# Last convolution: padded DRAM scratch, one load in long runs, shifted copies made on chip in two steps, ScalarE evicts

### What is the reference?

```python
x = x + L0(_gn(x), ...)   # layer 0: layernorm, 1x1 and 3x3 convolutions, channel attention, layernorm
x = x + L1(_gn(x), ...)   # layer 1, below

def L1(x, w_avg, b_avg, w_max, b_max, w_mix, gamma, beta):      # k = 7, pad = 3
    x_w = gelu(x.mean((2, 3)) @ w_avg.T + b_avg + x.max((2, 3)) @ w_max.T + b_max)
    xr = (x_w[:, :, None] * w_mix[None]).reshape(b, c, k, k)
    Gx = sqrt(sum(xr * xr, axis=(2, 3), keepdims=True))
    kern = gamma * (xr * Gx / (Gx.mean(axis=1, keepdims=True) + EPS)) + beta
    return depthwise_conv(x, kern, padding=3)
```

### What does the change do?

The scratch's rows get the pitch of the tile's rows, 134 words in place of 128, with x1 at word 3 of each row; nine DMAs in stage one fill the scratch with zeros, since its pads are read as well. A window of 12 channels is then one run of 12 x 134 words for each row, and the tile is laid out window, channel, word. Only the first unit still loads all four shifts (by starting the run later); the others load shift 0 alone. ScalarE writes the pads after the load has landed. Shift 1 is a flat copy moved by one word, 2 windows by ScalarE and 3 by VectorE; then VectorE copies shifts 0 and 1 (64 partitions) to shifts 2 and 3, moved by two words. ScalarE evicts the three jobs of windows 0 to 3, VectorE only the last one.

```diff
@@ -104,12 +104,17 @@
 
 FAR = SHIFTS - 1
 XS = XW + FAR - 1
+CL_XS = CL * XS
 
 XW_SLOTS = 3
 
+ACT_WINDOWS = 2
+
 UNITS_AHEAD = 1
 
-ACT_WINDOWS = WINDOWS - 1
+ZEROED_BLOCKS = 9
+ZERO_FILLS = -(-PADDED * CL_XS // (P * PX))
+assert ZERO_FILLS % ZEROED_BLOCKS == 0
 COLS = P // QUAD
 
 UC = 12
...
@@ -149,7 +155,8 @@
             return ctx.enter_context(nc.semaphore(name))
 
         v_dram = nc.dram_tensor("v_scratch", (C, HW), F32, kind="Internal").ap()
-        x1_dram = nc.dram_tensor("x1_scratch", (PADDED, CL, W), F32, kind="Internal").ap()
+        x1_flat = nc.dram_tensor("x1_scratch", (ZERO_FILLS * P * PX,), F32, kind="Internal").ap()
+        x1_dram = x1_flat[0:PADDED * CL * XS].rearrange("(y c w) -> y c w", c=CL, w=XS)[:, :, PAD:PAD + W]
 
         ps = ctx.enter_context(nc.psum_tensor("ps", [P, 8, 512], F32))
 
...
@@ -253,7 +260,7 @@
         o = max(o, o_tail_end)
         attn, o = carve(o, G, PAIR)
         rk_row, o = carve(o, G, PAIR)
-        xw1, o_taps = carve(o_acc, UC, WINDOWS, XS)
+        xw1, o_taps = carve(o_acc, WINDOWS, UC, XS)
         taps, o_taps_end = carve(o_taps, CL, STEPS, OUT_Y)
         o_pass2_end = max(o, o_taps_end)
         assert o_pass2_end <= o_end_acc
...
@@ -415,15 +428,14 @@
 
 
         def copies_of(u):
-            return range(SHIFTS) if u < UNITS_AHEAD else (0, FAR)
-
-        def loads_of(u, copies):
-
-            first = copies if u % XW_SLOTS < UNITS_AHEAD else 1
-            return WINDOWS * (first + u // XW_SLOTS)
-
-        def width_of(u, r):
-            return XS if r == 0 and u >= UNITS_AHEAD else XW
+            return range(SHIFTS) if u < UNITS_AHEAD else (0,)
+
+        def loads_of(u):
+
+            return sum(WINDOWS * len(copies_of(e)) for e in range(u % XW_SLOTS, u + 1, XW_SLOTS))
+
+        def width_of(u):
+            return XW if u < UNITS_AHEAD else XS
 
         def banks_of(b, e):
             return ps[:, JB * (b % JOB_SETS):JB * (b % JOB_SETS) + e, 0:CL * STEPS].rearrange("p j n -> p n j")
@@ -504,6 +516,13 @@
                 sp.wait_ge(pool_step, pool_count(i, c))
                 store_v(i, POOL_CHUNKS[c] // 3)
 
+            def zero_x1(b):
+
+                n = ZERO_FILLS // ZEROED_BLOCKS
+                sp.wait_ge(const_set, 6)
+                sp.dma_start(x1_flat[n * b * P * PX:n * (b + 1) * P * PX].rearrange("(n p w) -> p n w", n=n, p=P),
+                             zeros.unsqueeze(1).broadcast_to([P, n, PX])).then_inc(x1_zeroed, 16)
+
             for i in range(NB):
                 if i != 0:
                     store_chunk(i - 1, 2)
@@ -513,6 +532,8 @@
 
                     sp.wait_ge(u_ready, i * U_TILES + U_TILES)
                     sp.dma_start(xin[:, i % 2], xr[:, :, (i + 2) * PX:(i + 3) * PX]).then_inc(x_in[i % 2], 16)
+                if 1 <= i <= ZEROED_BLOCKS:
+                    zero_x1(i - 1)
             store_chunk(NB - 1, 2)
 
             sp.wait_ge(tail_tap, 5 * M9)
@@ -537,6 +558,7 @@
             for g in range(G):
                 sp.wait_ge(v_stored[g], 16 * NB)
             sp.wait_ge(tail_stored, 16 * G)
+            sp.wait_ge(x1_zeroed, 16 * ZEROED_BLOCKS)
             for T in range(V_SLOTS):
                 load_v2(T)
             for dst, src in ((wT[:, 0], w_avg), (wT[:, 1], w_max), (wmx, w_mix_ch), (betam, betam_in), (wmk, wmk_in),
@@ -546,10 +568,10 @@
             def load_windows(u, v):
 
                 for r in copies_of(u):
-                    sp.dma_start(xw[u % XW_SLOTS][WIN_Y * r:WIN_Y * (r + 1), :, v, PAD - r:PAD - r + W],
-                                 x1_dram[OUT_Y * v:OUT_Y * v + WIN_Y, UC * u:UC * (u + 1)]
-                                 ).then_inc((far_in if r else base_in)[u % XW_SLOTS], 16)
-
+                    first = (OUT_Y * v * CL + UC * u) * XS + r
+                    rows = x1_flat[first:first + WIN_Y * CL * XS].rearrange("(y n) -> y n", y=WIN_Y)
+                    sp.dma_start(xw[u % XW_SLOTS][WIN_Y * r:WIN_Y * (r + 1), v].rearrange("p c w -> p (c w)"),
+                                 rows[:, 0:UC * XS]).then_inc(base_in[u % XW_SLOTS], 16)
 
             for T in range(T2 + 3):
                 if T + V_SLOTS < T2:
...
@@ -934,29 +959,34 @@
 
 
             def fill_pads(u):
+                act.wait_ge(base_in[u % XW_SLOTS], 16 * loads_of(u))
                 for r in copies_of(u):
                     rows = slice(WIN_Y * r, WIN_Y * (r + 1))
-                    for lo, hi in ((0, PAD - r), (PAD - r + W, width_of(u, r))):
+                    for lo, hi in ((0, PAD - r), (PAD - r + W, width_of(u))):
                         if hi > lo:
                             ins = A(xw[u % XW_SLOTS][rows, :, :, lo:hi],
-                                    chb[rows, 1, UC * u:UC * (u + 1)].unsqueeze(2).unsqueeze(3).broadcast_to([WIN_Y, UC, WINDOWS, hi - lo]),
+                                    chb[rows, 1, UC * u:UC * (u + 1)].unsqueeze(1).unsqueeze(3).broadcast_to([WIN_Y, WINDOWS, UC, hi - lo]),
                                     ACT.Copy)
                 ins.then_inc(pads_filled, 1)
 
-            def shift(u, r, windows):
-
-                act.wait_ge(base_in[u % XW_SLOTS], 16 * loads_of(u, 1))
+            def shift(u):
+
+                src = xw_flat[u % XW_SLOTS]
                 act.wait_ge(pads_filled, u + 1)
-                A(xw[u % XW_SLOTS][WIN_Y * r:WIN_Y * (r + 1), :, windows, 0:XW],
-                  xw[u % XW_SLOTS][0:WIN_Y, :, windows, r:r + XW], ACT.Copy).then_inc(act_shifted, 1)
-
-            act.wait_ge(mean_row_ready, 1)
-            for u in range(2):
-                fill_pads(u)
+                A(src[WIN_Y:2 * WIN_Y, 0:ACT_WORDS], src[0:WIN_Y, 1:ACT_WORDS + 1], ACT.Copy).then_inc(act_near, 1)
+
+            def copy_job(u, q):
+                g, nth = divmod(u, STORE_UNITS)
+                n = JOBS * u + q
+                act.wait_ge(job_done, n + 1)
+                A(og[:, g % 2, 0:NY, QC * nth + q], ps[:, n % BANKS, :].rearrange("p (v w) -> p v w", w=W),
+                  ACT.Identity, bias=row_const[:, QC * u + q:QC * u + q + 1]).then_inc(job_copied, 1)
 
             act.wait_ge(wnorm_done, G + 1)
             act.wait_ge(gate_in, 1)
             A(l1v[:, 4], l1v[:, 3], ACT.Gelu, bias=zero1[:, 0:1]).then_inc(gelu_done, 1)
+            act.wait_ge(mean_row_ready, 1)
+            fill_pads(0)
 
 
             for b in range(1, W_JOBS, 2):
@@ -966,21 +996,25 @@
                   banks_of(b, e), ACT.Copy).then_inc(w_copied[1], 1)
 
 
-            act.wait_ge(w_copied[0], (W_JOBS + 1) // 2)
-            act.wait_ge(w_copied[1], W_JOBS // 2)
-            act.wait_ge(x1_padded, 16 * 2 * LG)
-            fill_pads(2)
-            for u in range(UNITS_AHEAD, NU):
-                if XW_SLOTS <= u + 1 < NU:
-
-                    act.wait_ge(job_done, JOBS * (u + 2 - XW_SLOTS))
-                    fill_pads(u + 1)
-                shift(u, 2, slice(0, ACT_WINDOWS))
+            fill_pads(1)
+            shift(1)
+            act.wait_ge(row_const_set, 1)
+            for u in range(NU):
+                g = u // STORE_UNITS
+                if u % STORE_UNITS == 0 and g >= 2:
+
+                    act.wait_ge(og_stored[g % 2], 16 * COLS * (WINDOWS - POOL_STORES) * (g // 2))
+                    act.wait_ge(og_pool_stored[g % 2], 16 * COLS * POOL_STORES * (g // 2))
+                for q in range(QC):
+                    copy_job(u, q)
+                if u + 2 < NU:
+                    fill_pads(u + 2)
+                    shift(u + 2)
 
         @block.tensor
         def _(pe):
             mm = pe.matmul
-            pe.wait_ge(const_set, 5)
+            pe.wait_ge(const_set, 6)
             pe.wait_ge(wraw_scaled, 1)
 
             for m in range(G):
@@ -1271,17 +1305,19 @@
 
 
             for u in range(NU):
-                pe.wait_ge(base_in[u % XW_SLOTS], 16 * loads_of(u, 1))
-                pe.wait_ge(far_in[u % XW_SLOTS], 16 * loads_of(u, FAR))
                 pe.wait_ge(pads_filled, u + 1)
                 if u >= UNITS_AHEAD:
-                    pe.wait_ge(act_shifted, u + 1 - UNITS_AHEAD)
-                    pe.wait_ge(dve_shifted, u + 1 - UNITS_AHEAD)
+                    pe.wait_ge(act_near, u + 1 - UNITS_AHEAD)
+                    pe.wait_ge(dve_near, u + 1 - UNITS_AHEAD)
+                    pe.wait_ge(far_shifted, u + 1 - UNITS_AHEAD)
                 for q in range(JOBS):
                     n = JOBS * u + q
                     if n >= BANKS:
 
-                        pe.wait_ge(job_copied, n - BANKS + 1)
+                        if q < QC:
+                            pe.wait_ge(job_copied, QC * (u - BANKS // JOBS) + q + 1)
+                        else:
+                            pe.wait_ge(last_copied, u - BANKS // JOBS + 1)
                     for t in range(QC if q == QC else 1):
                         for h in range(STEPS):
                             for c in range(COLS):
@@ -1289,10 +1325,10 @@
                                 x_cols = slice(SHIFTS * h, SHIFTS * h + W)
```

(67 more changed lines are left out.)

### What did one profiled run look like?

One profiled execution on the slowest core, in us unless ns is written; L12 is line 12 of the kernel. 1 busy time (PEld: TensorE's weight loads), 2 busy tenths in 40 slices (PEclk: granted clock), 3 DMA queues, 4 the chain that ended last, 5 costly groups with the idle time before them and its releaser, 6 DMA issues.

```text
span 1823.2 us, 35077 instructions; the slowest of 8 cores (1788.0 to 1823.2 us)
## 1 busy us (share of the span) xinstructions
PE 1495.0 (82%) x14225; PEld 822.1 (45%) x14225; DVE 1472.1 (81%) x1507; ACT 1337.2 (73%) x1882; POOL 1147.5 (63%) x533
## 2 busy tenths in 40 slices
PE   0279999989899999898899999998588888576655
PEld 0244445445445544454455444544455555342222
DVE  5839978798897898898978978989559988957664
ACT  0037968789798797797897977979578987645552
POOL 2017967678797797787877967979147776703221
PEclk9569878899999999999999999999799998868887
DMA  9921110101102101112011011000499999679996
GB/s 305 328 59 38 40 58 24 47 31 52 59 24 59 47 24 59 41 42 59 24 59 47 36 47 49 34 24 24 118 235 256 265 257 239 164 145 230 230 230 146
DMA packets 159685, 194.03 MB, mean 106 GB/s; under 512 B 9628, under 2 KB 117260, under 8 KB 156196
## 3 DMA queue, kind: packets, MB, share of 16 engines
q1 hardware_dynamic: 156644, 186.98, 38.9%
q0 software_dynamic: 2880, 4.80, 0.9%
HBM read 140.62 MB, written 51.12 MB: 105 GB/s over the span
## 4 chain that ended last, share of the span: by engine, by line
DVE 31%; ACT 21%; PE 21%; DMA 9%; issue 9%; SPq 4%; POOL 4%; ACTq 0%; POOLq 0%; DVEq 0%
DVE ps L1388 14%; PE ps L1037 11%; ACT arena L755 8%; DMA arena<-in_x 5%; POOL arena L652 3%; ACT arena L730 3%; DVE arena L1368 3%; SPq L549 2%; PE ps L1296 2%; DMA arena<-x_scratch 2%; ACT arena L779 2%; DVE arena L1503 2%; DVE arena L1499 2%; ACT ps L740 2%; DVE arena L1487 2%
## 5 line engine op out<-in xcount | busy, mean ns | idle before, releaser
L652 POOL TENSOR_TENSOR arena<-arena 128x1024 f32<-128x1024 f32 (+1 forms) x384 | 901.8, 2352 | 257.4 <-ACT arena L755 215.1
L1388 DVE SCALAR_TENSOR_TENSOR ps<-arena,dw,ps 128x1024 f32<-128x1024 f32 (+1 forms) x672 | 821.1, 1274 | 164.7 <-ACT ps L740 161.1
L1037 PE MATMUL ps<-arena 128*128 128x512 f32 x1728 | 838.5, 628 | 0.7 <-ACT arena L730 0.5
L1037 PEld LDWEIGHTS ps<-arena 128*128 128x128 f32 x1728 | 325.5, 200 | 335.8 <-issue 327.6
L755 ACT ACTIVATE arena<-arena,dw 128x1024 f32<-128x1024 f32 (+1 forms) x432 | 473.7, 1143 | 0.9 <-POOL arena L652 0.9
L730 ACT ACTIVATE arena<-ps,bias_u 128x512 f32<-128x512 f32 x288 | 197.0, 684 | 153.2 <-PE ps L1037 152.7
L1296 PE MATMUL ps<-arena 128*26 128x128 f32 (+1 forms) x1536 | 124.4, 484 | 58.9 <-ACT arena L950 57.2
L441 POOL DMA_DIRECT2D out<-arena x60 | 40.1, 677 | 186.0 <-DVE arena L1637 186.0
L1049 PEld LDWEIGHTS ps<-ident,arena 128*128 128x128 f32 x762 | 93.6, 144 | 138.3 <-issue 64.0
L1049 PE MATMUL ps<-ident,arena 128*128 128x128 f32 x762 | 120.3, 283 | 30.1 <-DVE arena L1368 19.3
L673 POOL TENSOR_TENSOR arena<-arena 128x1024 f32<-128x1024 f32 x32 | 78.1, 2441 | 99.0 <-ACT arena L884 70.9
(11 more groups left out here) (169 smaller groups left out, 1580.5 us busy)
## 6 DMA issues: line engine op xcount, KB each, us to landing
arena<-x_scratch SPq DMA_DIRECT2D x170, 192.0 KB, 6.6
arena<-in_x SPq DMA_DIRECT2D x24, 1024.0 KB, 11.3
arena<-in_x SPq DMA_DIRECT2D x16, 1536.0 KB, 9.5
arena<-in_x SPq DMA_DIRECT2D x32, 768.0 KB, 7.9
arena<-v_scratch SPq DMA_DIRECT2D x32, 768.0 KB, 8.0
v_scratch<-arena SPq DMA_DIRECT2D x45, 512.0 KB, 2.9
x_scratch<-arena SPq DMA_DIRECT2D x32, 256.0 KB, 4.3
out<-arena SPq DMA_DIRECT2D x68, 78.0 KB
```

Source lines behind the costliest of these rows:

```text
L652: nc.gpsimd.tensor_tensor(acc, acc if z > 1 else part(e - 1), part(e), ALU.add).then_inc(pool_step, 1)
L1037: ins = mm(ps[:, 4 + t % 2, :], wc[:, k, P * m:P * (m + 1)], xin[:, odd, k, TILE * j:TILE * (j + 1)], start=(k == 0), stop=(k == G - 1))
L1388: V.scalar_tensor_tensor(out=dst if last else acc, in0=ubuf[:, m, r0 + dy:r1 + dy, dx:dx + W], scalar=dw[:, m, 3 * dy + dx:3 * dy + dx + 1 ...
```

### How fast was the old version?

| what | before |
|---|---|
| time, median of 3 runs | 1824.29 us (1821.22 to 1824.31) |
| profiled execution: time, span of its slowest core | 1825.09 us, 1823.2 us |
| PE, DVE, ACT, POOL busy, share of the span | 82%, 81%, 73%, 63% |
| DMA, whole span | 159685 packets, 194.03 MB; under 2 KB 117260 of them |
| first slice of 45.6 us (input in long runs) | DMA 9 tenths busy, 305 GB/s |
| 1320 to 1560 us, second pass | DMA share 0.9 to 1.1, 190 to 264 GB/s |
| 1600 to 1823 us, convolution | 82810 packets, 44.04 MB, 82792 of them under 8 KB, 81232 under 2 KB |
| final matmul ends, last instruction ends | 1811.3 us, 1823.2 us |

### What did the forecast say?

Transfers were taken to bound the convolution's units. A 48 us gain, less some 8 us kept back and 2 us in the second pass, gave 1824 - 38 = 1786 us, between 1765 and 1812 in 8 of 10 cases.

### Faster or slower?

The kernel now needs 2.2% more time.

The kernel became slower: 1865.05 us (median) after, 1822.76 us before, a ratio of 1.0224 with a 95% interval of 1.0197 to 1.0251.

A forecast was written before the change was run, and what follows sets the result against it.

The forecast's parts named there:

- What bounds the convolution: Convolution: transfers pace its 16 units, one every 12.2 us, with the DMA engines full at 230 GB/s.
- The engines' terms: Convolution, per unit: VectorE about 8 us, ScalarE under 6, TensorE 8.2; the engines become the limit, 8.8 us a unit.
- The net gain of the stage: Convolution: 14 units x (12.2 - 8.8) = 48 us, less some 8 us for first units, end and imperfect overlap.
- The zero fills: Stage one: the fills of the scratch lie where the DMA engines are idle; no cost was put in the sum.
- the second pass may lose 2 us to the new row pitch: Second pass: the scratch's new row pitch may cost 2 us.
- The way to the other side: Second pass: x1's 512-byte stores at odd addresses, if doubled in cost, add up to 50 us, giving 1836 us; slower 0.08.

The follow-up runs named there:

- the dense one: The change, with x1's stores sent to a second DRAM tensor of gapless, aligned 512-byte rows, against the kernel before: 1762.35 and 1780.33 us, ratio 0.9724.

### Why was the prediction wrong?

The kernel took 1865.05 us where 1786 was forecast, and the main cause is this: x1's stores to the DRAM scratch, 24576 packets of 512 bytes a core (32 issues of 256 KB and 32 of 128 KB), start at addresses that are not multiples of 32 bytes once the rows have a pitch of 536 bytes with x1 at byte 12. The second pass, in which the DMA engines were already full, grew by 74 us (244.7 to 319.1, median of the cores), more than the 48 us that the convolution gained. With the same change and the stores sent to aligned rows of another tensor the kernel ran at 0.972 of the time before, about what the forecast had for the whole change (0.979), and the pass took 243.9 us. With the rows of that tensor moved by 12 bytes and nothing else it took 1898.22 us and the pass 361.1 us. With the pitch and start of the change alone, put into the kernel before, it took 1938.85 us and the pass 365.0 us.

- **What bounds the convolution** was said to be the transfers, a unit every 12.2 us at a full 230 GB/s. Right: with 1.82 MB a unit in place of 2.75 the units come every 8.28 us, and ScalarE's waits for loads fell from 71.5 us in 13 units to 10.8 us in 15.
- **The engines' terms** of the convolution were right: near copy 2.66 us (said 2.6), far copy 4.34 (4.3), ScalarE's share 2.89 (2.8). The unit was put at 8.8 us and took 8.28, of which VectorE works 7.56 (its two copies and one eviction). TensorE works 6.7 us of it (said 8.2), at a mean granted clock of 0.93 from 1750 to 1823 us; in the same stretch before, at 0.76, a unit took it 6.7 to 9.6 us. The net gain of the stage, put at 40 us (48 less 8), is 48.
- **The zero fills** were said to be free in stage one. Right: the second pass starts at 1303.7 us on core 2, 1304.7 before. Other cores start near 1325 us, in the trace before (four of them) and in the one after (six). In the two runs with the fills and with starts at 32 or 64 bytes all eight start between 1304.0 and 1315.0, and in the kernel before with the new pitch, which has no fills, between 1306.6 and 1313.2.
- **The step that failed: "the second pass may lose 2 us to the new row pitch."** It lost 74 us. The pitch itself is not what cost: rows of 576 bytes with starts at 32 or 64 bytes took 248.4 and 247.4 us. The price of a packet had been carried over from aligned stores, and the trace of the kernel before shows no odd one.
- **The way to the other side** was named: stores to odd starts, in a pass with full DMA engines, 1836 us if each cost double. The mechanism was this one, and its price too low. An estimate: each of the 16 DMA engines takes 24576 / 16 = 1536 of the packets; 74 us / 1536 = 48 ns on top of the 36 ns that 512 bytes take at 230 / 16 GB/s. That is 2.3 times an aligned packet in the change, and (365.0 - 244.7) us / 1536 = 78 ns more, 3.2 times, in the kernel before with the new pitch. The estimate puts all the growth down to the stores themselves, and the pass had little slack to absorb it: from 1400 to 1500 us of the trace before, the DMA share was 1.00 and VectorE was busy for 95 us. A chance of 0.08 for an end on this side was too small for a price that no row of before shows.

The Trainium skill ("Collectives: The Full Stack", Rules for kernel authors) asks for 32-byte aligned buffers, since that "Prevents HW read-modify-write". It says so of collectives; the runs here agree for plain stores to DRAM: with starts at byte 32 the pass took 248.4 us, with starts at byte 12 of the same rows 348.9. That something is read before it is written is not shown by a run: the pages of the aligned run and of the one moved by 12 bytes both count 126.75 MB read from HBM. That this is less than the 140.62 MB of the kernel before comes from the shorter loads of the scratch (95 issues of 201 KB in place of 170 of 192 KB).

What stays open: the same starts cost 74 us in the change and 120 us in the kernel before with the new pitch; starts of 12 bytes in a second tensor cost 105 and 117 us over the dense one. Neither gaps nor shared blocks order these numbers, and what else differs between them (the zero fills before the stores, another place in DRAM, the loads) was not taken apart. How such a start makes a packet dear is open too. A start at 16 bytes was not tried, and neither was the whole change with starts and pitch at multiples of 32 bytes, whose loads would read those rows.

### What carries over to other kernels?

When a layout in DRAM is changed to make loads long, look at every packet that writes to it: keep the start and the pitch multiples of 32 bytes, and widen the row's padding where that needs it (12 bytes was dear here, 32 and 64 were not). A pitch of 536 bytes looked harmless because it made the loads better; the stores that fill it run in another stage, and there the DMA engines were full. A stage that is far from the edit but shares the buffer belongs in the sum, and a price that no row shows should be weighed by what it would do in a full stage, not left at the aligned one.

### What did the runs show of the hardware?

- A 512-byte store packet to DRAM that starts 12 bytes into its row costs 2.3 to 3.2 times an aligned one, by the estimate above; at 32 or 64 bytes into a row of 576 it costs about the same as dense (the pass 248.4 and 247.4 us against 243.9).
- Loads of 512 bytes from odd starts cost hardly more: in the kernel before with the new pitch the convolution took 183.1 us against 180.0.
- The dear packets slow their neighbours: loads of unchanged form took 15.7 and 16.8 us to land in place of 7.0 and 7.7, with the DMA share at about 1 in both. A full share with fewer GB/s is how such packets are seen in a profile.
- GpSimd's issue of an output store took 1902 ns on average after the change and some 677 before:

```profile
L453 POOL DMA_DIRECT2D out<-arena x60 | 113.5, 1902 | 64.3 <-DVE arena L1672 63.8 <-issue 0.5
```

  The long ones end with a copy of VectorE. Here are two issues and the copy that ran beside each (start, duration):

```profile
1741.32 4.34 DVE L1654 COPY arena<-arena 64x8038 f32<-64x8038 f32 x1
1741.42 4.38 POOL L453 DMA_DIRECT2D out<-arena  x1
...
1748.97 4.34 DVE L1654 COPY arena<-arena 64x8038 f32<-64x8038 f32 x1
1749.07 4.38 POOL L453 DMA_DIRECT2D out<-arena  x1
```

  Each issue ends 0.14 us after its copy, and the last four, with no copy beside them, took 2.37 us together, 0.6 us each. In these rows an issue from GpSimd that meets a long copy lasts until the copy has ended. ScalarE waited 19.6 us for earlier output stores in this stretch; how much of that is due to the late issues was not tested.
